# Two products of a state-space block on 64 and 16 rows of TensorE's array in place of 128 padded rows

### What is the reference?

```python
params = x @ W_params.T                 # 64 columns for dt, 16 of B (unused), 16 of C
dt_unproj = params[..., :r]             # r = 64
C_proj = params[..., r + n:]            # n = 16
dt = softplus(dt_unproj @ W_dt.T + b_dt)
u = silu(causal depthwise conv of x, 4 taps)
A = -exp(A_log)
A_tilde = exp(dt[..., None] * A)        # decay of each of 16 states
B_tilde = (A_tilde - 1.0) / (A + 1e-10)
h_new = a * h + bt * uu[..., None]      # recurrence over 1024 tokens
y = einsum('bln,blen->ble', C_proj, h)
out = ((y + u * D) * silu(x @ W_z.T)) @ W_out.T
```

### Which lines change?

The weights of both products share one tile: dt's 64 rows at partitions 0 to 63, the 16 of rm at partitions 64 to 79. Each product now contracts over just its own rows, of weights and of params. The row of ones goes, with the zero fills of the unused rows; dt's bias is loaded one number to a partition by two small transfers, and ScalarE adds it as it reads the product, in both readings. The signal `s_pads` now comes from the fill of `ones`. The order of the events stays.

```diff
-        wdt_t, wrm_t = sb("wdt_t", [P, E]), sb("wrm_t", [P, E])
+        wk_t = sb("wk_t", [P, E])
...
+        dt_bias = consts[:, 2 * TJ + 1 + EH:2 * TJ + 1 + 2 * EH]
...
-                (wdt_t[0:R, :], W_dt),
+                (wk_t[0:R, :], W_dt),
...
-            sp.wait_ge(s_pads, 1)
-            sp.dma_start(wdt_t[ONE_ROW:ONE_ROW + 1, :], b_dt.rearrange("(o e) -> o e", o=1)).then_inc(w_landed, 16)
...
                 for h in range(EH):
                     sp.dma_start(d_skip[:, h:h + 1], D.rearrange("(h p o) -> h p o", p=P, o=1)[h]).then_inc(w_landed, 16)
+                    sp.dma_start(dt_bias[:, h:h + 1], b_dt.rearrange("(h p o) -> h p o", p=P, o=1)[h]).then_inc(w_landed, 16)
...
-                    pe.matmul(dst[:], wdt_t[:, h * P:(h + 1) * P], params[:, c * CH:(c + 1) * CH],
+                    pe.matmul(dst[:], wk_t[0:R, h * P:(h + 1) * P], params[0:R, c * CH:(c + 1) * CH],
                               start=True, stop=True).then_inc(done(ev), 1)
...
-                    pe.matmul(dst[:], wrm_t[:, h * P:(h + 1) * P], params[:, c * CH:(c + 1) * CH],
+                    pe.matmul(dst[:], wk_t[C_ROW:PROWS, h * P:(h + 1) * P], params[C_ROW:PROWS, c * CH:(c + 1) * CH],
                               start=True, stop=True).then_inc(done(ev), 1)
...
-                    nc.scalar.activation(y, bank(job)[:], ACT.Abs).then_inc(S["sp_exp"], 1)
+                    nc.scalar.activation(y, bank(job)[:], ACT.Abs, bias=dt_bias[:, h:h + 1]).then_inc(S["sp_exp"], 1)
...
-                    nc.scalar.activation(sp_r[:, c, :], bank(job)[:], ACT.Relu).then_inc(freed(job), 1)
+                    nc.scalar.activation(sp_r[:, c, :], bank(job)[:], ACT.Relu,
+                                         bias=dt_bias[:, h:h + 1]).then_inc(freed(job), 1)
...
-            for t in (wdt_t[R:P, :], wrm_t[:], xt[:, :, 0:KW - 1], u[0][:, :, 0:1], u[1][:, :, 0:1]):
+            for t in (xt[:, :, 0:KW - 1], u[0][:, :, 0:1], u[1][:, :, 0:1]):
...
-            then(nc.vector.memset(params[R:P, :], 0.0))
-            nc.vector.memset(params[ONE_ROW:ONE_ROW + 1, :], 1.0).then_inc(s_pads, 1)
+            nc.vector.memset(ones[:], 1.0).then_inc(s_pads, 1)
             then(nc.vector.memset(inv_a_u, 0.0))
-            then(nc.vector.memset(ones[:], 1.0))
...
-            nc.vector.tensor_copy(wrm_t[C_ROW:C_ROW + N, :], du_bank[C_ROW:C_ROW + N, 0:E]).then_inc(s_kept, 1)
+            nc.vector.tensor_copy(wk_t[C_ROW:C_ROW + N, :], du_bank[C_ROW:C_ROW + N, 0:E]).then_inc(s_kept, 1)
```

More of the change, by code:

```diff
@@ L65 @@
 OUT_SCALE = 1.0 / Q
-C_ROW, ONE_ROW = 64, 96
+C_ROW = 64
 PROWS = C_ROW + N
@@ L564, in macaron_kernel @@
         part_ident = sb("part_ident", [P, P], F16)
-        consts = sb("consts", [P, 2 * TJ + 1 + EH + 1])
+        consts = sb("consts", [P, 2 * TJ + 1 + 2 * EH + 1])
         minus_half, eps = consts[:, 0:TJ], consts[:, TJ:2 * TJ]
         ones, d_skip = consts[:, 2 * TJ:2 * TJ + 1], consts[:, 2 * TJ + 1:2 * TJ + 1 + EH]
+        dt_bias = consts[:, 2 * TJ + 1 + EH:2 * TJ + 1 + 2 * EH]
         a_coef = sb("a_coef", [P, EH, N])
@@ L572, in macaron_kernel @@
         carry = sb("carry", [P, 2, N, EH, 1])
-        flag = consts[0:1, 2 * TJ + 1 + EH:].bitcast(I32)
+        flag = consts[0:1, 2 * TJ + 1 + 2 * EH:].bitcast(I32)
         flag_f = stats[0:1, 0, 0, 0:1]
@@ L655, in freed @@
             return free[K.bank[job]]
-        LANDED = 16 * 9
+        LANDED = 16 * 10
         block = ctx.enter_context(nc.Block())
```

### What did one profiled run look like?

One profiled execution on the slowest core, in us unless ns is written; L12 is line 12 of the kernel. 1 busy time (PEld: TensorE's weight loads), 2 busy tenths in 40 slices (PEclk: granted clock), 3 DMA queues, 4 the chain that ended last, 5 costly groups with the idle time before them and its releaser, 6 DMA issues.

```text
span 2248.0 us, 27771 instructions
## 1 busy us (share of the span) xinstructions
PE 2122.2 (94%) x8708; PEld 1282.5 (57%) x8708; DVE 2125.0 (95%) x2297; ACT 1957.5 (87%) x2900; POOL 1885.0 (84%) x1446
## 2 busy tenths in 40 slices
PE   7977999999999999999999999999999999998488
PEld 4543656656565665656566565656656565565245
DVE  2699999999999999999999999999999999999992
ACT  5989898999989899898989989899898989996782
POOL 2688889898988989898898988889899888988663
PEclk9988999999999999999999999999999999999689
DMA  2122343444344344434444443444444444433120
GB/s 93 58 66 84 133 151 132 158 143 150 123 159 145 129 160 141 151 132 150 141 142 151 141 150 133 149 142 141 151 145 140 149 142 142 146 133 121 61 75 29
DMA packets 112024, 291.15 MB, mean 130 GB/s; under 512 B 11201, under 2 KB 45314, under 8 KB 111874
## 3 DMA queue, kind: packets, MB, share of 16 engines
q1 hardware_dynamic: 111874, 289.35, 37.8%
HBM read 271.49 MB, written 17.83 MB: 129 GB/s over the span
## 4 chain that ended last, share of the span: by engine, by line
PE 34%; DVE 17%; ACT 15%; issue 13%; POOL 10%; DVEq 0%; POOLq 0%; ACTq 0%
PE work L793 14%; PE work L781 11%; DVE g_bank L1281 9%; POOL acc L1121 7%; DVE ring L1317 5%; ACT ring L1042 4%; ACT L860 3%; PE work L810 3%; ACT xt_lo L911 2%; PE work L803 2%; PE work L761 1%; POOL hid L1089 1%; PE work L847 1%; ACT hid L932 1%; ACT odd L924 1%
## 5 line engine op out<-in xcount | busy, mean ns | idle before, releaser
L1281 DVE TENSOR_TENSOR_SCAN g_bank<-du_bank,ring 128x1024 f32<-128x1024 f32 (+1 forms) x512 | 1099.0, 2152 | 6.4 <-ACT ring L1042 1.4
L1121 POOL TENSOR_TENSOR acc<-acc,ring 128x1024 f32<-128x1024 f32 x512 | 1023.8, 2000 | 70.1 <-DVE ring L1317 44.4
L793 PE MATMUL work<-wd_t,hid 128*128 128x256 f32 x3072 | 679.8, 379 | 3.5 <-DVE hid L1234 2.9
L1317 DVE SCALAR_TENSOR_TENSOR ring<-g_bank,inv_a,ring 128x1024 f32<-128x1024 f32 (+1 forms) x576 | 660.5, 1152 | 10.1 <-POOL acc L1121 7.6
L793 PEld LDWEIGHTS work<-wd_t,hid 128*128 128x128 f32 x3072 | 583.7, 190 | 108.2 <-issue 20.7
L1042 ACT ACTIVATE ring<-dt,a_coef 128x1024 f32<-128x1024 f32 (+1 forms) x576 | 582.7, 1047 | 8.2 <-DVE g_bank L1281 7.1
L1089 POOL TENSOR_TENSOR hid<-hid,odd 128x512 f32<-128x512 f32 x256 | 277.8, 1094 | 131.6 <-ACT hid L932 94.0
L781 PE MATMUL work<-xt_hi,wg_t 128*128 128x512 f16 x768 | 296.3, 386 | 15.6 <-ACT hid L932 6.7
L781 PE MATMUL work<-xt_hi,wu_t 128*128 128x512 f16 x768 | 294.5, 383 | 15.6 <-ACT odd L924 8.4
L860 ACT ACT_TABLE_LOAD x231 | 296.4, 1283 | 4.1
L781 PE MATMUL work<-xt_lo,wg_t 128*128 128x512 f16 x768 | 295.3, 385 | 0.0
(11 more groups left out here) (98 smaller groups left out, 2610.8 us busy)
## 6 DMA issues: line engine op xcount, KB each, us to landing
ring<-c_rows SPq DMA_DIRECT2D x448, 512.0 KB, 3.7
ring<-c_rows SPq DMA_DIRECT2D x64, 256.0 KB, 3.1
x_in<-L_attn_x SPq DMA_DIRECT2D x30, 512.0 KB, 3.9
out<-x_fin SPq DMA_DIRECT2D x30, 512.0 KB, 4.2
x_fin<-L_attn_x SPq DMA_DIRECT2D x2, 512.0 KB, 5.9
c_rows<-params SPq DMA_DIRECT2D x32, 32.0 KB, 3.3
out<-x_in SPq DMA_DIRECT2D x2, 512.0 KB, 3.0
ring<-L_ffn_w_gate SPq DMA_DIRECT2D x1, 768.0 KB, 5.8
```

Of the source, the lines that this page charges most:

```text
L793: last = pe.matmul(dst[:, j * E:(j + 1) * E], hid[:, K.unit[f, bt, c, m] % HIDS, t:t + P], wd_t[:, m, :], start=(m == 0), stop=(m == HM - 1))
L1121: nc.gpsimd.tensor_tensor(v, v, shaped(bt, cg[:, K.number[ev[1:]] % TERMS, :]), ALU.add).then_inc(S["summed"], 1)
L1281: scan = nc.vector.tensor_tensor_scan(g, du_h, d_h, first[0], ALU.add, ALU.mult)
L1317: nc.vector.scalar_tensor_tensor(v, g, inv_a[:, h, s:s + 1], c_row, ALU.mult, ALU.mult).then_inc(S["weighted"], 1)
```

### What were the times without the change?

| | |
|---|---|
| median of 3 runs | 2249.23 us (2248.78 to 2249.27) |
| profiled execution | 2249.76 us, span 2248.0 us, mean granted clock 0.979 |
| TensorE, products | 2122.2 us busy (94%), 8708 instructions |
| TensorE, weight loads | 1282.5 us (57%) |
| VectorE | 2125.0 us (95%) |
| ScalarE | 1957.5 us (87%) |
| GpSimd | 1885.0 us (84%) |
| chain that ended last | PE 34%, DVE 17%, ACT 15%, issue 13%, POOL 10% |

### What did the forecast say?

TensorE and VectorE were taken to bound the steady stretch together, 948.0 and 953.8 us busy of 960. Borders +5 us and the start -1.6 us summed to +3 us, 2252 us, 8 in 10 between 2236 and 2276 us.

### Did it help?

New time over old: 1.0092, so slower.

The kernel after takes 2269.69 us (2269.35 to 2270.25, 4 runs) against 2249.22 us before on the same chip: a ratio of 1.0092, 95% interval 1.0074 to 1.0109. It is slower by 20.5 us.

A forecast was written before the change was run, and what follows sets the result against it.

The forecast's parts named there:

- three outcomes: Whole kernel's time against before: faster by over 0.2% 0.28, within 0.2% 0.33, slower by over 0.2% 0.39.
- the reason given: TensorE's changed products: borders between whole-array and part-array products cost time, without overlap of rm and dt, +5 us.
- the full cost of the products: TensorE: if each border costs the whole 0.16 us and all of it reaches the end, 2278 us.
- Fewer rows shorten neither: TensorE's changed products: fewer rows shorten neither the 0.43 us between a product's two record starts nor their 1.02 us span.
- The borders between whole-array and part-array products: TensorE, twelve borders a sequence: emptying the array at each costs up to 12 x 16 x 0.16 = 31 us.
- a third of it: TensorE's borders: 10 us taken of the up to 31 us, half hidden by VectorE's pace, so +5 us.
- rm and dt do not overlap: TensorE's two side-by-side pairs a sequence: no overlap, as row groups differ in size; overlap would save at most 14 us.
- The bias on ScalarE adds no instruction: ScalarE's readings of the dt product: the bias adds no instruction, its small load is off the path; no time counted.
- The first normalization about 1.6 us sooner: Start of the kernel: without the two fills of params the first normalization begins about 1.6 us sooner, -1.6 us.
- Half of TensorE's loss is hidden: Of the 10 us that borders cost TensorE, VectorE's pace hides half, leaving +5 us.

### Why the forecast had the side and the range and missed the size

The forecast was 2252 us, a range of 2236 to 2276 us, and slower by over 0.2% as the likeliest of three outcomes at 0.39. The kernel measured 2269.69 us against 2249.22 us, 20.5 us more where 3 us were forecast.

The main cause: the products on 64 and 16 of the array's 128 rows cost TensorE more time, not less. With dt's bias left out in both, the kernel took 2263.01 us with the products on their own rows and 2251.80 us with them over 80 rows, which use the whole array: 11.2 us. The smaller cause: the bias on ScalarE. With both products on the whole array the kernel took 2257.58 us with the bias and 2251.80 us without it: 5.8 us. Each of the two figures is known to about 4 us.

The side came out for the reason given, since the products alone make 0.5%, but at 0.39 against 0.33 and 0.28 it was barely forecast. The range held because its upper end had room for the full cost of the products; over a quarter of the loss came from the bias, for which the forecast had no term. The measured terms, 11.2 and 5.8 us and 2.0 us with both undone, give 19.0 of the 20.5 us; the rest lies within the intervals.

- "Fewer rows shorten neither" record: right. A product took 0.86 us on the whole array and, set alone on a part of it, 1.05 us.
- The borders between whole-array and part-array products: the mechanism was right, the term too small. The full cost was put at 0.16 us a border, 31 us in all; a third of it was taken by guess and halved for VectorE's pace, which gave +5 us where 11.2 us were measured. A product's distance to the next grew by 0.19 us, and 0.09 us more lie ahead of a run, which is 0.28 us for a lone product, 0.14 us for each of its two borders. So the price of a border was right, and the third was the miss: where 10 us of TensorE were put, the stretch at clock 1.00 gives 1.54 us a sequence, an estimated 25 us over sixteen. (Over the whole run TensorE's busy time grew by 32.0 us, 2122.2 to 2154.2 us, but that includes stages where the clock was lower than before.)
- What a border costs its time by: the first weight load of a product no longer runs under the product in front. Before, it started 0.21 us ahead of its product; after, together with it. The Trainium skill, TensorEngine Tiling (Array Packing), section Key Properties, says that a change of the tiling mode drains the engine. The trace agrees as far as each such change costs time, 1.05 us in place of 0.86 us; whether the array empties or only the load is kept back, no row tells apart. The Trainium skill, TensorE: Matmul & The Clock Gate, section The mechanism, says that a load is pulled ahead of products in flight where the rows don't conflict or where it goes to the background weight buffer. Of what overlaps it says that a load does so only where the groups of rows differ. The traces differ from this last sentence, and they decide: on the whole array the load that started 0.21 us ahead ran under another product on the same rows. No load ran ahead across a change in the size of the group.
- rm and dt do not overlap, as their groups differ in size: right. In the kernel after they start 1.05 us apart. With rm widened to 64 rows with zeros, they start 0.01 us apart in one of the two pairs of a sequence and 0.55 to 0.76 us in the other, whose second bank came free later. Even then the time was hardly lower (ratio 1.0074 against 1.0092, within the intervals), since the transposes behind the first pair waited 0.8 us a sequence for ScalarE to free a bank.
- "The bias on ScalarE adds no instruction" and so counts zero: this step failed. The bias makes each of 128 readings 0.09 us longer (0.60 to 0.69 us), 11.5 us of ScalarE, and TensorE waits for ScalarE. With both products on the whole array, TensorE's idle time over eleven sequences was 18.8 us without the bias and 25.0 us with it; a wait of 2.8 us for the bank that the second reading frees was new, the rest was waits for later work of ScalarE. The Trainium skill, ScalarE: Activation LUTs, section What ACT_TABLE_LOAD costs, says that each pointer operand of one number to a partition adds about 93 ns to an ACTIVATE; the trace agrees, with 90 ns.
- The first normalization about 1.6 us sooner: it came 1.4 us sooner (5.52 against 6.93 us), but the gain did not reach the end. With both causes undone, and only this left of the change, the kernel took 2251.80 us, ratio 1.0012 (1.0002 to 1.0021), no gain at all. Behind the middle of the run the same 1026 products took TensorE 257.89 us at a granted clock of 0.89 where they had taken 253.63 us at 0.91, and that part of the run was 2.26 us longer. Why the clock was lower stays open.
- Half of TensorE's loss is hidden: roughly right, in the stretch at clock 1.00. With the bias left out in both, TensorE was busy 14.1 us more over eleven sequences and the stretch 8.35 us longer; for the whole change it was 17.0 and 12.6 us. The rest came out of TensorE's idle time. That VectorE's pace is what hid it, no run tests.
- The loss is not proportional. Against both products on the whole array, with the bias kept, dt alone on its 64 rows made TensorE busy 9.4 us more over those eleven sequences and them 1.5 us longer, as idle time took up the rest; rm's 8.6 us on top made them 5.6 us longer.

### What carries over to other kernels?

A product on fewer rows of TensorE's array was no shorter here than one on all of them; set alone among whole-array products it cost the hidden weight load at each change (0.28 us for a lone one). Even products of equal group size on disjoint rows, which do run side by side, gave nothing here: TensorE then waited for the reader of their banks. Zeros in a product's unused rows were free, also as 80 rows in place of 128. A bias row that rides along in a product's idle rows was cheaper than a bias from a tile on ScalarE, where TensorE waits for ScalarE. An operand that adds no instruction still has to be priced, by the rows of the same engine with and without it. And where a few microseconds are compared, the granted clock of each stretch is compared first: the start and the end of these runs had lower clocks that differed from run to run.

### What did the runs show of the hardware that was not expected?

- A float32 product over 80 rows has the pace of one over 128 (0.86 us); over 64 or 16 rows, among products on the whole array, it has 1.05 us.
- Two float32 products on rows 0 to 63 and 64 to 127 ran fully side by side, both passes of each, 1.07 us for the pair, in one of two pairs of a sequence; in the other the second product started 0.55 to 0.76 us after the first. The same two with 64 and 16 rows ran one after the other in 2.10 us.
- A bias tile on a reading of 512 columns cost 0.09 us, whether the function was the absolute value or the positive part.
